# DLRM tower: layers of the first pass skipped by a branch, first table loaded ahead of the row numbers, row numbers in longer pieces

## The diff under test

TensorE's loop body gets four branches on the loop counter: the two halves of layer 1, layer 2 and layer 3 are skipped where n is 0. The buffers of zeros and the semaphore counts that stood for a block -1 go, and the thresholds move down by one. SyncE loads the first table before the row numbers. The row numbers lie in DRAM by block, so that a piece that held 1 KB for each table and partition is now one run of all tables of the piece, and they come in three pieces (2, 3 and 4 tables) in place of two (5 and 4).

```diff
--- before.py
+++ after.py
@@ -48,7 +48,7 @@
 OH_RING = 16
 OH_CHUNK = 4
 AHEAD = 16
-OH_PARTS = [(0, 5), (5, N_OH)]
+OH_PARTS = [(0, 2), (2, 5), (5, N_OH)]
 STAGES, STAGE_K = 4, 8
 
 
@@ -152,7 +152,7 @@
         idx_ready = [sem(f"idx_ready{i}") for i in range(2)]
         dense_ready = sem("dense_ready")
         rows_ready = [[sem(f"rows_ready{j}_{g}") for g in range(XB)] for j in range(2)]
-        ids_ready = [sem(f"ids_ready{i}") for i in range(2)]
+        ids_ready = [sem(f"ids_ready{i}") for i in range(len(OH_PARTS))]
         onehot_made = sem("onehot_made")
         onehot_used = sem("onehot_used")
         oh_evac = sem("oh_evac")
@@ -166,7 +166,6 @@
         g_evac = sem("g_evac")
         g_out = sem("g_out")
         z_in = [sem(f"z_in{t}") for t in range(3)]
-        zt_ones = sem("zt_ones")
         z_high_ready = sem("z_high_ready")
         z_low_ready = sem("z_low_ready")
         l1_done = sem("l1_done")
@@ -259,8 +258,8 @@
 
             def load_ids(i, n):
                 t0, t1 = OH_PARTS[i]
-                src = ids_onehot[t0:t1, bass.ds(n * BLOCK, BLOCK)].partition_broadcast(P)
-                sp.dma_start(ids_b[:, t0:t1, :], src).then_inc(ids_ready[i], 16)
+                src = ids_onehot[bass.ds(n * (N_OH * BLOCK) + t0 * BLOCK, (t1 - t0) * BLOCK)].partition_broadcast(P)
+                sp.dma_start(ids_b[:, t0:t1, :].rearrange("p t b -> p (t b)"), src).then_inc(ids_ready[i], 16)
 
             def load_dense(n):
                 sp.dma_start(xd_raw[:, :], dense_t[:, bass.ds(n * BLOCK, BLOCK)]).then_inc(dense_ready, 16)
@@ -275,16 +274,17 @@
                 read_products(sp, tiles)
 
             def store_y(n):
-                sp.wait_ge(y_copied, n + 3)
+                sp.wait_ge(y_copied, n + 2)
                 sp.dma_start(y[:, bass.ds(n * BLOCK, BLOCK)], y_row).then_inc(y_out, 16)
 
             sp.dma_start(idx[:, 0:2, :], idx_rows[:, 0:2, :]).then_inc(idx_ready[0], 16)
+            load_item(0)
             load_ids(0, 0)
-            load_item(0)
             load_item(1)
+            load_item(2)
             load_ids(1, 0)
-            load_item(2)
             load_item(3)
+            load_ids(2, 0)
             sp.dma_start(idx[:, 2:SUBS, :], idx_rows[:, 2:SUBS, :]).then_inc(idx_ready[1], 16)
             load_dense(0)
             sp.dma_start(b2_sb[:, :], b2).then_inc(small_ready, 16)
@@ -295,10 +295,9 @@
             for part, (_, t1) in enumerate(OH_PARTS):
                 sp.wait_ge(onehot_made, K_AT[t1])
                 load_ids(part, 1)
-            sp.wait_ge(xd_low_ready, 2)
+            sp.wait_ge(xd_low_ready, 1)
             sp.wait_ge(xt_dense, 1)
             load_dense(1)
-            sp.wait_ge(zt_ones, 1)
 
             def steps(n, loads):
                 turn_products(n, range(3))
@@ -308,7 +307,7 @@
                         sp.wait_ge(onehot_made, n * OH_ALL + (OH_ALL + K_AT[t1]))
                         load_ids(part, n + 2)
 
-                    sp.wait_ge(xd_low_ready, n + 3)
+                    sp.wait_ge(xd_low_ready, n + 2)
                     sp.wait_ge(xt_dense, n + 2)
                     load_dense(n + 2)
                 store_y(n)
@@ -412,11 +411,11 @@
             def layer1(i, half):
                 if half == 0:
                     pe.wait_ge(split_low, len(ITEMS))
-                    pe.wait_ge(xd_high_ready, i + 1)
-                    pe.wait_ge(xd_low_ready, i + 1)
+                    pe.wait_ge(xd_high_ready, i)
+                    pe.wait_ge(xd_low_ready, i)
                 else:
 
-                    pe.wait_ge(y_copied, i + 1)
+                    pe.wait_ge(y_copied, i)
                 for m in range(2 * half, 2 * half + 2):
                     mm = slice(m * P, (m + 1) * P)
                     out = bank_m[half][:, (m % 2) * BLOCK:(m % 2 + 1) * BLOCK]
@@ -425,7 +424,7 @@
                     for t, size in enumerate(Z_SIZE):
                         low_ready = None
                         if m == 0 and t == 0:
-                            pe.wait_ge(z_high_ready, i + 1)
+                            pe.wait_ge(z_high_ready, i)
                             low_ready = (z_low_ready, i + 1)
                         last = split_product(out, w1_high[0:size, t + 1, mm], w1_low[0:size, t + 1, mm],
                                              zt_high[0:size, t, :], zt_low[0:size, t, :],
@@ -463,14 +462,18 @@
                         transpose_rows(n, 0, t // 2)
                 for g in range(N_OH // 2, XB):
                     transpose_rows(n, 0, g)
-                layer1(n, 0)
+                with pe.If(n > 0):
+                    layer1(n, 0)
                 transpose_rows(n, 1, 0)
-                layer1(n, 1)
+                with pe.If(n > 0):
+                    layer1(n, 1)
                 interactions(n, 0)
                 transpose_rows(n, 1, 1)
-                layer2(n)
+                with pe.If(n > 0):
+                    layer2(n)
                 transpose_rows(n, 1, 2)
-                layer3(n)
+                with pe.If(n > 0):
+                    layer3(n)
                 for g in range(3, XB):
                     transpose_rows(n, 1, g)
                 interactions(n, 1)
@@ -524,18 +527,18 @@
                 nc.scalar.copy(zt_high[:, :, :].rearrange("p t b -> p (t b)"), zt_flat).then_inc(z_high_ready, 1)
 
             def round_h1(n, i):
-                act.wait_ge(l1_done, n * 2 + (i + 3))
+                act.wait_ge(l1_done, n * 2 + (i + 1))
                 nc.scalar.activation(h1_high[:, 2 * i:2 * i + 2, :].rearrange("p t b -> p (t b)"),
                                      bank_m[i][:, :], ACT.Relu).then_inc(h1_high_ready, 1)
 
             def relu_h2(n):
-                act.wait_ge(l2_done, n + 2)
+                act.wait_ge(l2_done, n + 1)
                 for m in range(2):
                     nc.scalar.activation(h2[:, m, :], bank_m[0][:, m * BLOCK:(m + 1) * BLOCK], ACT.Relu,
                                          bias=b2_sb[:, m:m + 1]).then_inc(h2_ready, 1)
 
             def copy_y(n):
-                act.wait_ge(l3_done, n + 2)
+                act.wait_ge(l3_done, n + 1)
 
                 act.wait_ge(y_out, n * 16 + 16)
                 nc.scalar.copy(y_row, bank_m[1][0:1, 0:BLOCK]).then_inc(y_copied, 1)
@@ -581,8 +584,6 @@
                     if XB > 4:
                         rows_to_xt(0, 0, 4)
             rows_to_xt(0, 1, 0)
-
-            act.wait_ge(l1_done, 2)
             round_dense(0)
             act.wait_ge(small_ready, 32)
             for g in range(2, XB, 2):
@@ -592,7 +593,6 @@
 
             act.wait_ge(g_out, 16 * BLOCKS)
             act.wait_ge(z_low_ready, BLOCKS)
-            act.wait_ge(zt_ones, 1)
             read_products(act, (1,))
             round_z(BLOCKS - 1)
             for i in range(2):
@@ -646,12 +646,12 @@
                                       src).then_inc(x_evac_dve, 1)
 
             def dense_low(n):
-                dve.wait_ge(xd_high_ready, n + 2)
+                dve.wait_ge(xd_high_ready, n + 1)
                 nc.vector.tensor_tensor(xd_low[:, :], xd_raw[:, :], xd_high[:, :].bitcast(F32),
                                         ALU.subtract).then_inc(xd_low_ready, 1)
 
             def z_low(n):
-                dve.wait_ge(z_high_ready, n + 2)
+                dve.wait_ge(z_high_ready, n + 1)
                 nc.vector.tensor_tensor(zt_low[:, :, :], zt[:, :, :], zt_high[:, :, :].bitcast(F32),
                                         ALU.subtract).then_inc(z_low_ready, 1)
 
@@ -682,14 +682,10 @@
 
             for i in range(2):
                 nc.vector.memset(bank_c[i][:, :], 0.0).then_inc(g_evac, 1)
-            nc.vector.memset(xd_high[:, :].bitcast(F32), 0.0).then_inc(xd_high_ready, 1)
-            nc.vector.memset(xd_low[:, :].bitcast(F32), 0.0).then_inc(xd_low_ready, 1)
-            nc.vector.memset(zt_high[:, :, :].bitcast(F32), 0.0).then_inc(z_high_ready, 1)
-            nc.vector.memset(zt_low[:, :, :].bitcast(F32), 0.0).then_inc(z_low_ready, 1)
-            nc.vector.memset(h1_high[:, :, :].bitcast(F32), 0.0).then_inc(h1_high_ready, 2)
-            nc.vector.memset(h1_low[:, :, :].bitcast(F32), 0.0).then_inc(h1_low_ready, 2)
+            dve.sem_inc(h1_high_ready, 2)
+            dve.sem_inc(h1_low_ready, 2)
             dve.sem_inc(h2_ready, 2)
-            dve.sem_inc(y_copied, 2)
+            dve.sem_inc(y_copied, 1)
             dve.sem_inc(y_out, 16)
             dve.sem_inc(oh_evac, 2)
             dve.sem_inc(x_evac_act, 1)
@@ -702,7 +698,7 @@
                 if i < len(TABLE_ITEMS) and what[0] >= 1 and what[1] == 0:
                     make_onehots(0, K_AT[what[0]], K_AT[what[0] + 1], first=True)
             dve.wait_ge(split_low, len(ITEMS))
-            nc.vector.memset(zt_flat, 1.0).then_inc(zt_ones, 1)
+            nc.vector.memset(zt_flat, 1.0).then_inc(z_low_ready, 1)
             make_onehots(1, 0, AHEAD // 2)
             g_from_psum(0, 0)
             rows_to_xt(0, 1, 1)
```

(2 more changed lines are left out.)

## What the kernel has to compute

```python
e = jnp.stack([tbl_0[ids[:, 0]], ..., tbl_25[ids[:, 25]]], axis=1)
combined = jnp.concatenate([dense[:, None, :], e], axis=1)
interactions = jnp.einsum('bfd,bgd->bfg', combined, combined)
iu, ju = jnp.triu_indices(27, k=1)
z = jnp.concatenate([dense, interactions[:, iu, ju]], axis=1)
h = jnp.concatenate([z, dense], axis=1)
h = jnp.maximum(h @ W_top1 + b_top1, 0.0)      # 607 x 512
h = jnp.maximum(h @ W_top2 + b_top2, 0.0)      # 512 x 256
y = h @ W_top3                                 # 256 x 1
```

## Where the time went without the edit

| what | value |
|---|---|
| time, median of 3 (lowest to highest) | 402.0 us (401.13 to 402.07) |
| the profiled execution: time / span | 401.84 us / 399.8 us |
| TensorE matmul busy, share of the span | 332.1 us, 83% |
| GpSimd busy | 264.9 us, 66% |
| VectorE busy | 250.6 us, 63% |
| ScalarE busy | 109.1 us, 27% |
| TensorE by slice of 10 us, in tenths | `0267738669998999899989998999899989999157` |
| VectorE by slice | `4469972328936893779367937793779386933101` |
| GpSimd by slice | `6777787575777777777777777777777777730000` |
| DMA engines by slice | `6999779224454457544444486438543554310300` |
| chain that ended last, by engine | PE 75%, DMA 8%, DVE 7%, issue 4%, ACT 3% |

### Its profile

The page is one execution under the profiler, slowest core; times in us unless marked ns, Lnnn a source line. Parts: engine busy times, 40 slices in busy tenths (PEclk is TensorE's granted clock), DMA queues, the critical chain, the costliest instruction groups (busy, mean ns, idle before and its releaser), DMA issues.

```text
span 399.8 us, 14714 instructions
## 1 busy us (share of the span) xinstructions
PE 332.1 (83%) x6204; PEld 306.2 (77%) x6204; DVE 250.6 (63%) x679; ACT 109.1 (27%) x230; POOL 264.9 (66%) x279
## 2 busy tenths in 40 slices
PE   0267738669998999899989998999899989999157
PEld 0266628559997999799979997899789978997155
DVE  4469972328936893779367937793779386933101
ACT  1234341012432233223422342225222422242011
POOL 6777787575777777777777777777777777730000
PEclk9999978698999999999999999999999999999659
DMA  6999779224454457544444486438543554310300
GB/s 62 236 235 241 196 129 119 76 57 146 91 102 119 154 88 93 126 152 96 99 121 150 94 93 130 146 93 98 124 145 96 102 125 142 90 26 0 111 15 0
DMA packets 36230, 45.14 MB, mean 113 GB/s; under 512 B 18189, under 2 KB 29077, under 8 KB 36218
## 3 DMA queue, kind: packets, MB, share of 16 engines
q1 hardware_dynamic: 26974, 27.02, 33.8%
q0 software_dynamic: 8704, 17.84, 16.8%
q10 hardware_dynamic: 540, 0.13, 0.1%
HBM read 37.88 MB, written 7.09 MB: 112 GB/s over the span
## 4 chain that ended last, share of the span: by engine, by line
PE 75%; DMA 8%; DVE 7%; issue 4%; ACT 3%; SPq 2%; ACTq 0%
PE bank_oh L397 17%; PE bank_oh L398 15%; PE bank_c L380 13%; PE bank_m L409 7%; DMA stage<-tbl_dram 7%; PE bank_m L405 7%; PE bank_x L362 7%; PE bank_m L406 7%; DVE onehot L629 3%; PE bank_m L455 2%; DVE tab_low L613 2%; DVE XT L645 1%; SPq L227 1%; ACT stage L534 1%; DMA prods_dram<-stage 1%
## 5 line engine op out<-in xcount | busy, mean ns | idle before, releaser
L344 POOL DMA_INDIRECT rows<-tbl_dram,idx x272 | 264.2, 971 | 88.5 <-issue 79.5
L629 DVE TENSOR_SCALAR onehot<-ids_b,row_id 125x256 fp32r<-125x256 int32 x576 | 180.9, 389 | 13.7 <-DMA ids_b<-ids_onehot_dram 9.1
L397 PE MATMUL bank_oh<-onehot,tab_high 125*128 125x256 f32 x576 | 153.1, 302 | 29.0 <-DVE tab_low L613 17.1
L398 PE MATMUL bank_oh<-onehot,tab_low 125*128 125x256 f32 x576 | 146.3, 290 | 0.0
L397 PEld LDWEIGHTS bank_oh<-onehot,tab_high 125*128 125x128 f32 x576 | 113.8, 198 | 36.1 <-issue 21.0
L398 PEld LDWEIGHTS bank_oh<-onehot,tab_low 125*128 125x128 f32 x576 | 114.4, 199 | 0.0
L380 PE MATMUL bank_c<-XT 128*27 128x27 f32 x4096 | 52.3, 194 | 16.1 <-issue 6.5
L380 PEld LDWEIGHTS bank_c<-XT 128*27 128x27 f32 x4096 | 44.5, 104 | 25.2 <-issue 21.6
L500 ACT COPY XT<-bank_oh 128x256 f32<-128x256 f32 (+1 forms) x80 | 31.5, 482 | 92.1 <-PE bank_oh L398 92.1
L508 ACT COPY XT<-bank_x 128x512 f32<-128x512 f32 (+1 forms) x64 | 39.9, 624 | 23.4 <-PE bank_x L362 23.4
L639 DVE COPY stage<-bank_c 128x432 f32<-128x432 f32 x32 | 19.2, 604 | 40.1 <-PE bank_c L380 32.6
(11 more groups left out here) (42 smaller groups left out, 223.9 us busy)
## 6 DMA issues: line engine op xcount, KB each, us to landing
prods_dram<-stage SPq DMA_DIRECT2D x8, 864.0 KB
ids_b<-ids_onehot_dram SPq DMA_DIRECT2D x8, 640.0 KB, 10.6
rows<-tbl_dram,idx POOLq DMA_INDIRECT x272
ids_b<-ids_onehot_dram SPq DMA_DIRECT2D x8, 512.0 KB
stage<-tbl_dram SPq DMA_DIRECT2D x9, 448.0 KB
stage<-prods_dram SPq DMA_DIRECT2D x60, 31.5 KB
xd_raw<-dense_t_dram SPq DMA_DIRECT2D x8, 128.0 KB
stage<-prods_dram SPq DMA_DIRECT2D x32, 28.0 KB
```

What stands on the lines that cost most here:

```text
L344: nc.gpsimd.indirect_dma_start(out=rows[:, j, at, :], out_offset=None, in_=tables[ROW_FEATS[at] - 1], in_offset=bass.IndirectOffsetOnAxis( ...
L397: nc.tensor.matmul(out, tab_high[0:KROWS, at, :], moving, start=(k == 0), stop=False)
L398: last = nc.tensor.matmul(out, tab_low[0:KROWS, at, :], moving, start=False, stop=(k == KTS[t] - 1))
L629: nc.vector.tensor_scalar(onehot[0:KROWS, at % OH_RING, :], ids_b[0:KROWS, t, :], row_id[KTS[t]][0:KROWS, k:k + 1], None, ALU.is_equal).th ...
```

## Forecast, written ahead of the run

TensorE was taken to set the end. Gross gain 16.5 us (13.0 layers, 2.5 wait, 1 loading) less 6.1 us of branches gave 10.4 us net, so 391.5 us, range 386 to 399.5.

## Measured

Faster: a run takes 4.5% less time than it did.

| | before | changed |
|---|---|---|
| time, median | 402.03 us | 383.92 us |
| ratio, 95% interval | | 0.955, 0.952 to 0.958 |
| profiled execution: time / span | 401.84 / 399.8 us | 383.59 / 381.8 us |
| VectorE ends the tables (start of the sum at L610) | 52.1 us | 42.9 us |
| first lookup of pass 1 | 89.6 us | 65.1 us |

The kernel is 18.1 us faster; the forecast was 391.5 us with a lower bound of 386. The lead is 9.2 us at the end of the table phase, 24.5 us at the end of pass 0, 21.1 us at the start of pass 7 and 17.7 us at the last turn of rows: more was won than the time shows, and 6.8 us were given back.

A forecast was written before the change was run, and what follows sets the result against it.

The forecast's parts named there:

- The gain of the new loading: Table phase: the earlier first table and longer runs of row numbers save 1 us, an estimate, with DMA engines full.
- The skipped layers: Pass 0: layers on zeros hold TensorE for 4.49 + 3.10 + 3.76 + 1.65 = 13.0 us, which fall off the path whole.
- the wait ahead of them: Before pass 0's layers: TensorE waits 5.8 us for the weights' last remainder; pair products coming next save 2.5 us, an estimate.
- The branches were charged 5.6 us in full passes and 0.5 us in pass 0: TensorE's loop: 28 fall-through branches in seven passes at 0.2 us each cost 5.6 us; four taken jumps cost 0.5 us.
- The gathers don't take the gain away: Kernel's end: GpSimd gathers until 352.8 us, last rows turn at 367.5 us, so about 13 us of room remain.
- The rival named as the strongest: TensorE's loop: 28 branches at 0.6 us each take 16.8 us; all gain goes, 403 us; slower was given 0.08.

## Review

### Why the prediction was right in direction and wrong in size

The cause of the measured 18.1 us, as the runs show it: the row numbers' old layout put the runs of two tables 8 KB apart in DRAM, and read so by 128 partitions they held all DMA traffic to some 80 to 110 GB/s. With these short runs and their 8 KB put back into the changed kernel it took 394.1 us; with that distance alone then changed to 9 KB it took 383.2 us. So 10 to 11 of the 18.1 us hang on the distance. It acts twice: it makes the table phase long, and it holds up the code of TensorE's loop. The new loading by itself brought the kernel to 388.2 us (13 us), the branches by themselves to 398.0 us (about 3.4 us, by its ratio of 0.9915); together they reach 383.9 us, and reach 377.5 us when GpSimd has 14 gathers fewer to make.

Point by point:

- **The gain of the new loading was counted as 1 us; this is the largest step that failed.** The forecast saw the DMA engines full in the table phase and took this as a fixed load. From 10 to 40 us that was a fair reading (236 to 240 GB/s). The loss lay ahead of it: in the first 10 us the page has 62 GB/s at a busy share of 0.62, and from 2 to 12 us the engines moved 110 GB/s where the changed kernel moves 235. The table phase ended 9.2 us sooner (52.1 to 42.9 us). The fifth table's transfer, for which the chain waited, ended at 23.1 in place of 32.4 us.

- **Why the loading gained it.** Not by the order: with the first five tables' row numbers again ahead of the first table, the changed kernel took 383.1 us, and its table phase was 1.5 us longer. Not by the longer runs (the pieces themselves became smaller, 2, 3 and 4 tables in place of 5 and 4): with runs of 1 KB, 9 KB apart, it took 383.2 us, and its table phase ended at 42.8 us. With 1 KB runs 8 KB apart the table phase was 7.7 us longer, so the 8 KB distance was the cause. That the row numbers come in three pieces and not in two was not tested by itself. The Trainium skill, "DMA: Bandwidth & Descriptors", section "Latency and other measured facts", tells of HBM row pitches at large powers of two that lose up to half the rate and get it back by padding, and calls the mechanism (streams that meet in one channel) an inference. The pitches that it lists run from 512 KiB to 8 MiB, and its padding that worked is 4 KiB. Here the loss stands at 8 KB, where every partition reads the same rows, and 1 KB of padding was enough. The mechanism was not tested here either.

- **The skipped layers were counted as 13.0 us and the wait ahead of them as 2.5 us.** The wait was right: from the end of the tables to TensorE's next work 4.6 us pass and not 7.2, 2.5 us less. The sum of 15.5 us came close too, in part by luck: between the end of the tables and the start of pass 1 lie 22.2 us and not 37.5 us, 15.3 us less. In that stretch waits on "issue" fell by 2.6 us (6.5 to 3.9), but waits for copied rows rose by 2.5 us (0.8 to 3.3), and the pair products and turns now run at a granted clock of 0.51 and not 0.85, which took some 2.2 us (an estimate: TensorE is busy for 11.3 us, against 14.5 less the 5.4 of layers before). The forecast had none of these terms. And the gain held only under the new loading. With the branches alone, pass 1 started only 2.0 us sooner, since TensorE then stood still for 12.75 us in the pair products (3.32 us before). The layers on zeros had filled time in which its next instructions were still to come: their packet came between 69 and 70 us in the kernel before and in the one with the branches alone.

- **What that stall is.** Six packets of 16 KB of instructions come in the changed kernel, at 34 us and then at 47, 51, 56, 61 and 64 us, that is while TensorE goes through its loop for the first time, and none of this size in its other passes. That they are TensorE's is inferred from this and from the ends of its stalls. One of them is due while the row numbers of block 1 are on their way. With that transfer slow (block 1 alone in 1 KB runs 8 KB apart), the packet came at 61 us, as the transfer ended, and the stall was 14.4 us; with 2 KB in place of 8, all else the same, the packet came at 49 us and the stall was 2.4 us (389.3 against 383.5 us). So the slow transfer causes the stall. Where the packet is held is not shown: with all row numbers 8 KB apart the stall was 12.2 us, though from 50 to 62 us they kept the DMA engines only 32% busy. The Trainium skill, "Runtime: NRT & Kernel Launch", section "Instruction fetch mechanics", says that the sequencer drives a DMA queue of its own for blocks of 16 KiB, at a cost that is mostly hidden; the packets agree (16 KB each, on a queue of their own), and the 12 to 14 us here are a case where it was not hidden.

- **The branches were charged 5.6 us in full passes and 0.5 us in pass 0; this step failed too, for in full passes they cost nothing.** The periods of passes 2 to 4 are 40.4 us, against 40.4 to 40.8 us before. The same section of the Trainium skill's "Runtime: NRT & Kernel Launch" warns that a taken branch whose target is not at hand stalls the fetch. Here the four jumps are taken only in pass 0, where "issue" waits fell from 6.5 to 3.9 us with the whole change, and after pass 0 no instruction packet of 16 KB comes until the loop is over: the loop's own jump still costs some 0.45 us (2.7 us in 6 times), a branch that falls through nothing that can be seen. What the four taken jumps cost in pass 0 was not measured by itself.

- **"The gathers don't take the gain away" was wrong.** The forecast counted 13 us of room between the last gather and the last turn, against a gain of 10.4 us, and for that gain it would have held. With 24.5 us gained in pass 0 it did not: GpSimd needs 1.25 us for a gather, 34 in a pass, 42.5 us against TensorE's 40.4 us, so TensorE ran into it in the last passes. The changed kernel lost 6.4 us there: with 14 of the 272 gathers left out it took 377.5 us, and no wait for rows was left.

The errors add up: 391.5 - 8.2 (tables) - 6.1 (branches) + 6.4 (gathers) = 383.6 us, against 383.9 us measured. The terms of pass 0 that cancelled are hidden in this sum, so it is a tally and not a proof. The rival named as the strongest, branches of 0.6 us each, would have made each full pass 2.4 us longer; with the branches alone the full passes took 40.2 to 40.5 us.

### What to carry to other kernels

Read the DMA rate and not only the busy share: some 85 GB/s in one stretch and 240 GB/s in another pointed to the layout here, while the busy share in the slow stretches was anything from 0.3 to 0.9. The distance between runs is worth a try before their length or the order of loads is touched. Work that is taken out of a first pass may only uncover what it hid, here the loading of the loop's own code; look at what else ends at that place before the sum is made. It may also leave the engine at its lower clock for the work that stays. And where two engines have nearly equal periods (40.4 and 42.5 us here), count the room of the slower one against the whole gain at its upper bound, not against the likely gain.

### What the runs showed of the hardware that was not expected

- Row numbers that 128 partitions read from the same few runs of 1 KB held all DMA traffic to some 80 to 100 GB/s where the runs lay 8 KB apart, after about two fast microseconds (300 GB/s); where they lay 2 KB or 9 KB apart, the eight microseconds around the same transfer moved 247 to 257 GB/s. The queue's busy share in slow stretches was 86.6%, 85.3% and 32.2% in three runs, so it does not tell the case.
- Instructions come over the same DMA engines as data. TensorE's loop took six packets of 16 KB in its first pass and none of that size in the other seven (whose they are is inferred from the times); one such packet came 12 us later with block 1's runs 8 KB apart than with 2 KB, and the engine stood still for 14.4 us in place of 2.4.
- Branches that fall through in TensorE's loop, four in a pass, cost less than the traces can show: 40.4 us with them and without.
